# Two sets of split input tiles, filled one tile per step by ScalarE and GpSimd

## The chip, the cores and the metric

The kernel runs on one core of a Trainium2 chip. The core has five engines with an instruction stream each: TensorE (PE, matmuls into PSUM), VectorE (DVE), ScalarE (ACT), GpSimd (POOL) and SyncE (SP, which here issues nearly all transfers). They run side by side and wait for each other through semaphores only. The metric is the device time of one execution in microseconds; lower is better.

## The reference

Two cross-attention layers follow each other. `x` has 2 batches of 2048 rows with 512 columns, the context 2 batches of 128 tokens with 1024 columns.

```python
q = hidden_states @ Wq                      # (2, 2048, 1024), 16 heads of 64
k = encoder_hidden_states @ Wk
v = encoder_hidden_states @ Wv
logits = jnp.einsum('bhqd,bhkd->bhqk', q, k) * scale
logits = logits + col_bias[None, None, :, :]   # two masks on a few tokens
probs = jax.nn.softmax(logits, axis=-1)
out = jnp.einsum('bhqk,bhkd->bhqd', probs, v)
out = out.transpose(0, 2, 1, 3).reshape(B, HW, HEADS * HEAD_DIM) @ Wo + bo
out = out + residual
```

The output of the first layer is the input of the second. Everything is float32.

## The kernel before

**Split operands.** The matmuls take a reduced form of float32. To keep the accuracy each operand is split into a high part, a rounding copy, and a low part, the difference of the value and the copy. A product is then three matmuls: high times high, high times low, low times high. So each tile that goes to PE costs one copy and one subtraction on other engines first.

**Chunks and steps.** Activations lie transposed, columns on the 128 partitions. The 4096 rows of a layer are cut into 8 chunks of 512; with two layers there are 16 chunks. A chunk has 8 steps, one for each pair of heads, so there are 128 steps `k` (and ten more to drain). In step `k` PE does the logits of pair `k+1`, the second half of the logits of pair `k`, probabilities times values of pair `k-1` (line 615), an eighth of a chunk's output projection, ten steps behind (line 631, in two parts) and, at the end of the step, the query projection of pair `k+3` (line 556): 12 matmuls, four with `x_hi` and the high weights, four with `x_hi` and the low weights, four with `x_lo`. An ordinary step has 32 matmuls of 512 columns. So in step 5 of each chunk (`k % 8 == 5`) PE comes to the first projection of the next chunk and needs its split input.

**The split of the input.** SP loads the four 128x512 tiles of the next chunk into `x_f` in steps 0 to 3 (`load_x`, line 323). `x_hi` and `x_lo` exist once. They are read until the last projection of the present chunk, pair 7, at the end of step 4. Hence all of the split stands in step 5, behind a wait for `q_done`: ScalarE copies tiles 0 and 1 (line 759), GpSimd copies tiles 2 and 3 (line 1151) and subtracts tile 3 (line 1153), and DVE subtracts tiles 0 to 2 (line 946). The helpers `high_x` and `low_x` wait for a tile of a chunk by the counters of these engines.

**Other work per step.** ScalarE: the high part of q (`qa`, line 752), exponentials (line 830), high part of the probabilities (`p_hi`, 837), a copy of half of the output (844), its high part (`o_hi`, 855). GpSimd: normalise the output of pair `k-6` by the broadcast reciprocals (line 1137), low part of the probabilities (`p_lo`, two operations, line 1160), low part of the output (`o_lo`, 1144). DVE: block maxima (961), low part of q (`qb`, 953), row maxima into `mrow` (969), sums (1045), joining of the output (1059), the addition of the output projection (1067, 1072). SP: copies of `qa` and the maxima row into `qb` (lines 447, 449, 456), the broadcast `bc<-rows_d` (474), loads and stores of tiles. In 24 steps a weight slice is split as well, high part on ScalarE, low part on DVE (1083). In the first 8 steps the keys and values of the second layer are projected too, in groups (lines 669, 672 on PE; 789 on ScalarE and 1010 on DVE for the split of a group's weights).

Of the kernel before, what the change touches and what calls it, by code (L numbers as in the profile page):

```python
# [17 lines left out]
def two_cross_attentions(nc, xT, ctxT, masks, Wk0, Wk1, Wv0, Wv1, Wq0, Wq1, Wo, bo, idx, yT):  # L18
# [39 lines left out]
    with ExitStack() as ctx:  # L58
# [18 lines left out]
        x_hi = sb("x_hi", [P, XT, Q], F32R)  # L77
        x_lo = sb("x_lo", [P, XT, Q], F32R)
# [16 lines left out]
        mrow = sb("mrow", [32, 2, 32], F32R)  # L95
# [21 lines left out]
        ints = bc[:, 2, :].bitcast(I32)  # L117
        ext = tok[:, T:T + LAYERS * T].rearrange("p (l t) -> p l t", l=LAYERS)
# [49 lines left out]
        x_hi2_done = sem("x_hi2_done")  # L168
# [97 lines left out]
        def high_x(eng, c, t):  # L266
            if c == 0:
                eng.wait_ge(x_hi_done, t + 1)
            elif t < 2:
                eng.wait_ge(x_hi_done, XT + 2 * (c - 1) + t + 1)  # L270
            else:
                eng.wait_ge(x_hi2_done, 2 * (c - 1) + t - 1)

        def low_x(eng, c, t):
            if c == 0:
                eng.wait_ge(x_lo_done, t + 1)
            elif t < 3:
                eng.wait_ge(x_lo_done, XT + 3 * (c - 1) + t + 1)
            else:
                eng.wait_ge(x_lo2_done, c)  # L280
# [19 lines left out]
        def _(sp):  # L300
# [66 lines left out]
            def load_res(c, t):  # L367

                if c == TOTAL - 1:
                    low_x(sp, TOTAL - 1, 2)  # L370
                    low_x(sp, TOTAL - 1, 3)
                else:
                    sp.wait_ge(g_lo_done, GROUPS)
                    need(sp, y_out[t], 16 * c)
                src, col = x_source(c)
                sp.dma_start(res_tile(c * PAIRS + t), src[t * P:(t + 1) * P, col:col + Q]).then_inc(r_in[t], 16)
# [15 lines left out]
            for n in range(4, len(TILES)):  # L392
                w_load(n)
                l, w = TILES[n]
                if n == 11:

                    sp.wait_ge(c_lo_done, 4)
                    for t in range(XT):
                        load_x(0, t)
                if n == 8:  # L400

                    sp.wait_ge(consts, BIAS_STEPS)
                    for i, part in enumerate((m_hi, m_lo)):
                        for a in range(2):
                            sp.dma_start(sup_d[2 * a + i, :].rearrange("(r n) -> r n", n=P),
                                         part[a * MR // 2:(a + 1) * MR // 2, :].bitcast(F32)).then_inc(sup_out, 16)

# [127 lines left out]
        def _(pe):  # L535
            def project_q(k):
# [12 lines left out]
                for n in range(3 * XT):  # L549
                    wt, xx = ((wq_hi, x_hi), (wq_lo, x_hi), (wq_hi, x_lo))[n // XT]  # L550
                    t = n % XT
                    if i == 0 and n < XT:
                        high_x(pe, c, t)
                    if i == 0 and n >= 2 * XT:
                        low_x(pe, c, t)
                    mm = pe.matmul(q_bank(k)[:, :], wt[:, i, t, :], xx[:, t, :], start=(n == 0), stop=(n == 3 * XT - 1))  # L556
# [180 lines left out]
        def _(act):  # L737
# [16 lines left out]
            def split_x(c):  # L754

                need(act, q_done, PAIRS * c)
                for t in range(2 if c else XT):
                    act.wait_ge(x_in[t], 16 * (c + 1))
                    nc.scalar.copy(x_hi[:, t, :], x_f[:, t, :]).then_inc(x_hi_done, 1)

            for n, (l, w) in enumerate(TILES):
# [11 lines left out]
                if l == 0 and w == KTL + 2:  # L773
                    split_x(0)
# [92 lines left out]
            for k in STEPS:  # L867
# [4 lines left out]
                if k >= 0 and k % PAIRS == 5 and k // PAIRS < TOTAL - 1:  # L872
                    split_x(k // PAIRS + 1)
# [12 lines left out]
                if k in SLICE_OF:  # L886
                    slice_high(SLICE_OF[k])

        @block.vector  # L890
        def _(dve):
# [51 lines left out]
            def split_x(c):  # L943
                for t in range(3 if c else XT):
                    high_x(dve, c, t)
                    nc.vector.tensor_tensor(x_lo[:, t, :], x_f[:, t, :], x_hi[:, t, :], ALU.subtract).then_inc(x_lo_done, 1)  # L946
# [26 lines left out]
            for n, (l, w) in enumerate(TILES):  # L973
# [24 lines left out]
                if l == 0 and w == KTL + 2:  # L998
                    split_x(0)
# [85 lines left out]
            for k in STEPS:  # L1085
# [6 lines left out]
                if k >= 0 and k % PAIRS == 5 and k // PAIRS < TOTAL - 1:  # L1092
                    split_x(k // PAIRS + 1)
# [21 lines left out]
        def _(pool):  # L1115
# [13 lines left out]
            pool.wait_ge(consts, DVE_CONSTS)  # L1129
            for l in range(LAYERS):  # L1130
                pool.dma_start(ext_d[l, :, :], ext[EXT:P, l, :]).then_inc(ext_out, 16)
# [14 lines left out]
            def split_x(c):  # L1146

                pool.wait_ge(q_done, PAIRS * c)
                for t in range(2, XT):
                    pool.wait_ge(x_in[t], 16 * (c + 1))  # L1150
                    nc.gpsimd.tensor_copy(x_hi[:, t, :], x_f[:, t, :]).then_inc(x_hi2_done, 1)
                high_x(pool, c, 3)
                nc.gpsimd.tensor_tensor(x_lo[:, 3, :], x_f[:, 3, :], x_hi[:, 3, :], ALU.subtract).then_inc(x_lo2_done, 1)
# [8 lines left out]
            for k in STEPS:  # L1162
                if ok(k - NORM):
                    normalise(k - NORM)
                if k >= 0 and k % PAIRS == 5 and k // PAIRS < TOTAL - 1:
                    split_x(k // PAIRS + 1)
# [41 lines left out]
```

## Time and profile before

| | |
|---|---|
| median of 3 runs | 1108.36 us (1106.35 to 1112.87) |
| profiled execution, its own time | 1108.72 us |
| its span | 1106.9 us |
| PE busy | 1060.2 us, 96% |
| DVE busy | 932.7 us, 84% |
| ACT busy | 727.8 us, 66% |
| POOL busy | 713.7 us, 64% |
| granted PE clock | 0.998 of full speed |

The busy times are of one execution; the span is from its first to its last instruction and the execution's own time is 1.8 us longer. A share of busy time is an average over the whole span, and a busy engine may still be the one that is waited for in one step of eight.

### The profile page before, as it was taken

How to read it: one execution, taken by the hardware profiler on the slowest of the kernel's cores; microseconds unless marked ns; L12 is line 12 of the kernel's file. 1: busy time of each engine (PE TensorE's matmuls, PEld its weight loads, DVE VectorE, ACT ScalarE, POOL GpSimd, SP SyncE). 2: the span in 40 equal slices, each digit the busy share in tenths (PEclk: the TensorE clock that was granted, in tenths of full speed). 3: DMA queues.
4: the chain of work that ended last, by engine and by line, in shares of the span. 5: the costliest groups of instructions: out<-in, count | busy, mean ns of one | idle time of the engine just before them, and what ended most of it. 6: DMA issues, size and time to landing. Idle time of an engine off the chain costs nothing.

```text
span 1106.9 us, 17548 instructions
## 1 busy us (share of the span) xinstructions
PE 1060.2 (96%) x4960; PEld 866.1 (78%) x4960; DVE 932.7 (84%) x1470; ACT 727.8 (66%) x1260; POOL 713.7 (64%) x566
## 2 busy tenths in 40 slices
PE   6999899999999999999999999999999999999998
PEld 6889878787878887788877787787878787787867
DVE  8767789988898888889997898888898888889874
ACT  5556567766666766667766776666666666666661
POOL 2012457777676867668676767677676767667673
PEclk9999999999999999999999999999999999999999
DMA  7966556452646454354747554352537444352443
GB/s 282 331 199 210 156 156 174 113 161 79 172 107 188 139 145 119 102 163 114 215 106 210 152 167 126 99 155 79 175 100 200 120 136 129 91 164 77 139 127 97
DMA packets 101614, 165.36 MB, mean 149 GB/s; under 512 B 34192, under 2 KB 40464, under 8 KB 100368
## 3 DMA queue, kind: packets, MB, share of 16 engines
q1 hardware_dynamic: 101120, 164.19, 51.6%
q8 instruction: 42, 0.69, 0.3%
q14 instruction: 52, 0.43, 0.1%
q10 hardware_dynamic: 336, 0.02, 0.0%
q0 software_dynamic: 64, 0.03, 0.0%
HBM read 103.83 MB, written 26.28 MB: 118 GB/s over the span
## 4 chain that ended last, share of the span: by engine, by line
PE 86%; DVE 5%; issue 3%; POOL 3%; DMA 1%; ACT 1%; SPq 1%; DVEq 0%; POOLq 0%
PE bank L631 29%; PE bank L556 28%; PE bank L615 9%; PE bank L580 5%; PE bank L593 5%; DVE x_lo L946 3%; PE bank L687 2%; PE bank L672 2%; PE bank L669 2%; PE bank L695 2%; POOL p_lo L1160 1%; PE bank L603 1%; DVE o_f L1059 1%; DMA o_f<-Wk 1%; POOL o_f L1137 0%
## 5 line engine op out<-in xcount | busy, mean ns | idle before, releaser
L1160 POOL TENSOR_TENSOR p_lo<-probs,p_hi 128x512 fp32r<-128x512 f32 x256 | 334.5, 1328 | 139.1 <-ACT p_hi L837 139.1
L752 ACT CAST qa<-bank 64x512 fp32r<-64x512 f32 x256 | 148.8, 581 | 276.0 <-PE bank L556 271.1
L1137 POOL TENSOR_TENSOR o_f<-o_f,bc 128x512 f32<-128x512 f32 x128 | 166.2, 1298 | 191.5 <-DMA bc<-rows_d 191.5
L961 DVE TRANSPOSE_TENSOR_REDUCE mred<-bank 128x16 f32<-128x512 f32 x256 | 167.8, 693 | 67.3 <-PE bank L580 67.1
L631 PE MATMUL bank<-o_hi,wo_hi 128*128 128x512 f32 x512 | 210.3, 411 | 1.7 <-DVE res L1067 0.9
L631 PE MATMUL bank<-o_lo,wo_hi 128*128 128x512 f32 x512 | 200.3, 391 | 0.0
L631 PE MATMUL bank<-o_hi,wo_lo 128*128 128x512 f32 x512 | 200.1, 391 | 0.0
L953 DVE TENSOR_TENSOR qb<-bank,qa 64x512 fp32r<-64x512 f32 x256 | 171.3, 669 | 8.3 <-ACT qa L752 4.3
L1059 DVE TENSOR_TENSOR o_f<-bank,o_f 64x512 f32<-64x512 f32 x256 | 169.6, 663 | 5.3 <-ACT o_f L844 1.4
L1144 POOL TENSOR_TENSOR o_lo<-o_f,o_hi 128x512 fp32r<-128x512 f32 x124 | 165.5, 1334 | 11.1 <-ACT o_hi L855 7.3
L1045 DVE TRANSPOSE_TENSOR_REDUCE dsum<-probs 128x16 f32<-128x512 f32 x256 | 162.6, 668 | 0.3 <-ACT probs L830 0.3
L844 ACT COPY o_f<-bank 64x512 f32<-64x512 f32 x256 | 149.3, 583 | 10.5 <-POOL o_lo L1144 4.4
L556 PE MATMUL bank<-x_lo,wq_hi 128*128 128x512 f32 x512 | 141.6, 393 | 11.9 <-DVE x_lo L946 11.7
L837 ACT CAST p_hi<-probs 128x512 fp32r<-128x512 f32 x256 | 146.1, 625 | 7.0 <-PE bank L615 7.0
L830 ACT ACTIVATE probs<-bank 128x512 f32<-128x512 f32 x256 | 139.3, 596 | 10.5 <-POOL p_lo L1160 3.9
L556 PE MATMUL bank<-x_hi,wq_hi 128*128 128x512 f32 x512 | 137.4, 390 | 1.7 <-DVE qb L953 1.7
L556 PE MATMUL bank<-x_hi,wq_lo 128*128 128x512 f32 x512 | 136.9, 389 | 0.0
L556 PEld LDWEIGHTS bank<-x_lo,wq_hi 128*128 128x128 f32 x512 | 95.3, 188 | 37.2 <-DVE x_lo L946 18.4
L631 PEld LDWEIGHTS bank<-o_hi,wo_hi 128*128 128x128 f32 x512 | 96.3, 188 | 30.2 <-DVE res L1067 1.7
L556 PEld LDWEIGHTS bank<-x_hi,wq_hi 128*128 128x128 f32 x512 | 95.4, 188 | 22.0 <-issue 2.0
L631 PEld LDWEIGHTS bank<-o_lo,wo_hi 128*128 128x128 f32 x512 | 96.1, 188 | 20.9
L556 PEld LDWEIGHTS bank<-x_hi,wq_lo 128*128 128x128 f32 x512 | 96.1, 188 | 20.1
(132 smaller groups left out, 1533.2 us busy)
## 6 DMA issues: line engine op xcount, KB each, us to landing
bc<-rows_d SPq DMA_DIRECT2D x128, 256.0 KB
qa<-qa SPq DMA_DIRECT2D x128, 128.0 KB, 2.3
qb<-qa SPq DMA_DIRECT2D x128, 128.0 KB, 2.5
x_f<-x_d SPq DMA_DIRECT2D x36, 256.0 KB, 4.3
x_f<-xT SPq DMA_DIRECT2D x32, 256.0 KB, 4.1
res<-xT SPq DMA_DIRECT2D x32, 256.0 KB, 4.4
x_d<-res SPq DMA_DIRECT2D x32, 256.0 KB, 4.3
res<-x_d SPq DMA_DIRECT2D x28, 256.0 KB, 4.3
```

Source lines behind the costliest of these rows:

```text
L556: mm = pe.matmul(q_bank(k)[:, :], wt[:, i, t, :], xx[:, t, :], start=(n == 0), stop=(n == 3 * XT - 1))
L631: mm = pe.matmul(out_bank(u)[:, :], wt[:, hf, t, kk, :], oo[:, 4 * hf + kk, :], start=(kk == 0 and n == 0), stop=(kk == 3 and n == 2))
L752: nc.scalar.copy(qa[0:D, buf, h, :], q_bank(k)[h * D:(h + 1) * D, :]).then_inc(qhi_done, 1)
L837: nc.scalar.copy(p_hi[:, h, :], probs[:, h, :]).then_inc(phi_done, 1)
L844: nc.scalar.copy(o_f[h * D:(h + 1) * D, k % OBUF, :], pv_ps[h][D:P, :]).then_inc(olo_done, 1)
L953: nc.vector.tensor_tensor(qb[0:D, buf, h, :], q_bank(k)[h * D:(h + 1) * D, :], qa[0:D, buf, h, :], ALU.subtract).then_inc(qlo_done, 1)
L961: nc.vector.tensor_reduce(mred[:, buf, 16 * h:16 * h + 16], lg_ps[buf][h][:, :].rearrange("p (b q) -> p b q", q=32), AX_X, ALU.max, apply_ ...
L1045: nc.vector.tensor_reduce(dsum[:, k // 4 % 2, 32 * (k % 4) + 16 * h:32 * (k % 4) + 16 * h + 16], probs[:, h, :].rearrange("p (b q) -> p b ...
L1059: nc.vector.tensor_tensor(rows, pv_ps[h][0:D, :], rows, ALU.add).then_inc(oun_done, 1)
L1137: nc.gpsimd.tensor_tensor(o_f[:, k % OBUF, :], o_f[:, k % OBUF, :], bc[:, k % BBUF, :], ALU.mult).then_inc(on_done, 1)
L1144: nc.gpsimd.tensor_tensor(o_lo[:, i, :], o_f[:, k % OBUF, :], o_hi[:, i, :], ALU.subtract).then_inc(o_done, 1)
L1160: nc.gpsimd.tensor_tensor(p_lo[:, h, :], probs[:, h, :], p_hi[:, h, :], ALU.subtract).then_inc(plo_done, 1)
```

## The change

The split of chunk `c+1` is spread: ScalarE copies one tile at the end of each of steps 1 to 4 (`high_tile`), GpSimd subtracts one tile in each of steps 2 to 5, between the normalisation and `p_lo` (`low_tile`). Both wait only for the projections of chunk `c-1` to be done. DVE splits nothing but chunk 0. Since GpSimd may issue no transfers any more, the two stores of `ext_d` move to SP, ahead of the stores of the keys. `mrow` moves into the room of `tok`, a table that isn't read later. The wait of the last chunk's residual loads is for their own tile only.

```diff
-        x_hi = sb("x_hi", [P, XT, Q], F32R)
-        x_lo = sb("x_lo", [P, XT, Q], F32R)
+        x_hi = sb("x_hi", [P, 2, XT, Q], F32R)
+        x_lo = sb("x_lo", [P, 2, XT, Q], F32R)
...
-        mrow = sb("mrow", [32, 2, 32], F32R)
+        mrow = tok[0:32, 0:2 * 32].rearrange("r (s q) -> r s q", s=2).bitcast(F32R)
...
         def high_x(eng, c, t):
-            if c == 0:
-                eng.wait_ge(x_hi_done, t + 1)
-            elif t < 2:
-                eng.wait_ge(x_hi_done, XT + 2 * (c - 1) + t + 1)
-            else:
-                eng.wait_ge(x_hi2_done, 2 * (c - 1) + t - 1)
+            eng.wait_ge(x_hi_done, XT * c + t + 1)
...
             def load_res(c, t):
 
                 if c == TOTAL - 1:
-                    low_x(sp, TOTAL - 1, 2)
-                    low_x(sp, TOTAL - 1, 3)
+                    low_x(sp, TOTAL - 1, t)
...
+            sp.wait_ge(consts, DVE_CONSTS)
+            for l in range(LAYERS):
+                sp.dma_start(ext_d[l, :, :], ext[EXT:P, l, :]).then_inc(ext_out, 16)
...
-                    mm = pe.matmul(q_bank(k)[:, :], wt[:, i, t, :], xx[:, t, :], start=(n == 0), stop=(n == 3 * XT - 1))
+                    mm = pe.matmul(q_bank(k)[:, :], wt[:, i, t, :], xx[:, c % 2, t, :], start=(n == 0), stop=(n == 3 * XT - 1))
...
-            def split_x(c):
-
-                need(act, q_done, PAIRS * c)
-                for t in range(2 if c else XT):
-                    act.wait_ge(x_in[t], 16 * (c + 1))
-                    nc.scalar.copy(x_hi[:, t, :], x_f[:, t, :]).then_inc(x_hi_done, 1)
+            def high_tile(c, t):
+                need(act, q_done, PAIRS * (c - 1))
+                act.wait_ge(x_in[t], 16 * (c + 1))
+                nc.scalar.copy(x_hi[:, c % 2, t, :], x_f[:, t, :]).then_inc(x_hi_done, 1)
...
-                if k >= 0 and k % PAIRS == 5 and k // PAIRS < TOTAL - 1:
-                    split_x(k // PAIRS + 1)
...
+                if 1 <= k % PAIRS <= XT and k // PAIRS < TOTAL - 1:
+                    high_tile(k // PAIRS + 1, k % PAIRS - 1)
...
-            pool.wait_ge(consts, DVE_CONSTS)
-            for l in range(LAYERS):
-                pool.dma_start(ext_d[l, :, :], ext[EXT:P, l, :]).then_inc(ext_out, 16)
...
-            def split_x(c):
-
-                pool.wait_ge(q_done, PAIRS * c)
-                for t in range(2, XT):
-                    pool.wait_ge(x_in[t], 16 * (c + 1))
-                    nc.gpsimd.tensor_copy(x_hi[:, t, :], x_f[:, t, :]).then_inc(x_hi2_done, 1)
-                high_x(pool, c, 3)
-                nc.gpsimd.tensor_tensor(x_lo[:, 3, :], x_f[:, 3, :], x_hi[:, 3, :], ALU.subtract).then_inc(x_lo2_done, 1)
+            def low_tile(c, t):
+                need(pool, q_done, PAIRS * (c - 1))
+                high_x(pool, c, t)
+                nc.gpsimd.tensor_tensor(x_lo[:, c % 2, t, :], x_f[:, t, :], x_hi[:, c % 2, t, :], ALU.subtract)\
+                  .then_inc(x_lo2_done, 1)
...
-                if k >= 0 and k % PAIRS == 5 and k // PAIRS < TOTAL - 1:
-                    split_x(k // PAIRS + 1)
+                if 2 <= k % PAIRS <= XT + 1 and k // PAIRS < TOTAL - 1:
+                    low_tile(k // PAIRS + 1, k % PAIRS - 2)
...
-    nc = bacc.Bacc("TRN2", target_bir_lowering=False, num_devices=1)
+    nc = bacc.Bacc("TRN2", target_bir_lowering=False, num_devices=1, dynamic_dma_scratch_size=256)
```

GpSimd, chunk 3, from step 4 into step 6, before: `o_f<-o_f,bc` is the normalisation that opens a step, the `CAST` and the `x_lo` are the split for chunk 4.

```order
L1160 TENSOR_TENSOR p_lo<-probs,p_hi 128x512 x2
L1144 TENSOR_TENSOR o_lo<-o_f,o_hi 128x512
L1137 TENSOR_TENSOR o_f<-o_f,bc 128x512
L1151 CAST x_hi<-x_f 128x512 x2
L1153 TENSOR_TENSOR x_lo<-x_f,x_hi 128x512
L1160 TENSOR_TENSOR p_lo<-probs,p_hi 128x512 x2
L1144 TENSOR_TENSOR o_lo<-o_f,o_hi 128x512
L1137 TENSOR_TENSOR o_f<-o_f,bc 128x512
```

The same engine now, from step 1 of that chunk into step 3; steps 4 and 5 are like step 2.

```order
L1146 TENSOR_TENSOR p_lo<-probs,p_hi 128x512 x2
L1133 TENSOR_TENSOR o_lo<-o_f,o_hi 128x512
L1126 TENSOR_TENSOR o_f<-o_f,bc 128x512
L1138 TENSOR_TENSOR x_lo<-x_f,x_hi 128x512
L1146 TENSOR_TENSOR p_lo<-probs,p_hi 128x512 x2
L1133 TENSOR_TENSOR o_lo<-o_f,o_hi 128x512
L1126 TENSOR_TENSOR o_f<-o_f,bc 128x512
L1138 TENSOR_TENSOR x_lo<-x_f,x_hi 128x512
L1146 TENSOR_TENSOR p_lo<-probs,p_hi 128x512 x2
```

Two copies and a subtraction that stood together in step 5 are gone, and one subtraction stands between the normalisation and `p_lo` in each of four steps.

VectorE, chunk 3, step 5, before: `mrow` are the row maxima, `dsum` the sums of the probabilities, `o_f<-bank,o_f` the joining of the output that PE's values product waits for.

```order
L953 TENSOR_TENSOR qb<-bank,qa 64x512 x2
L969 TENSOR_REDUCE mrow<-bank 32x32
L946 TENSOR_TENSOR x_lo<-x_f,x_hi 128x512 x3
L1045 TENSOR_REDUCE dsum<-probs 128x16 x2
L1059 TENSOR_TENSOR o_f<-bank,o_f 64x512 x2
```

And now, at the same place, where `tok` is the new room of `mrow`:

```order
L947 TENSOR_TENSOR qb<-bank,qa 64x512 x2
L963 TENSOR_REDUCE tok<-bank 32x32
L1039 TENSOR_REDUCE dsum<-probs 128x16 x2
L1053 TENSOR_TENSOR o_f<-bank,o_f 64x512 x2
L1061 SCALAR_TENSOR_TENSOR res<-bank,bo_s,res 128x512
```

The three subtractions are gone, and the sums follow the row maxima directly.

## Rows read from the trace of the kernel before

**Rows 1.** Table of waits, TensorE: total us, times, longest us.
```profile
PE bank L556 <- DVE x_lo L946: 11.7, 11, 1.2
...
PE bank L615 <- DVE o_f L1059: 8.9, 11, 0.9
PE bank L672 <- DVE o_lo L1020: 1.9, 1, 1.9
```

**Rows 2.** Chain of waits, whole span: start us, length us, what.
```profile
193.76 2.72 PE bank L556 x12
...
202.59 2.74 PE bank L556 x12
...
698.39 2.72 PE bank L556 x12
...
720.72 2.72 PE bank L556 x12
...
735.48 2.72 PE bank L556 x12
...
743.02 2.72 PE bank L556 x12
749.27 2.15 DVE x_lo L946 x2
752.10 1.76 DVE x_lo L946
760.48 2.72 PE bank L556 x12
...
1010.46 2.72 PE bank L556 x12
```

**Rows 3.** Chain of waits at the change of layers, 590 to 640 us.
```profile
601.29 2.73 PE bank L556 x12
...
609.58 4.77 DMA qb<-mrow
...
620.13 2.72 PE bank L556 x12
```

**Rows 4.** Timelines of VectorE, then ScalarE, 103 to 152 us: start, length, engine, line.
```profile
123.27 2.47 DVE L946 TENSOR_TENSOR x_lo<-x_f,x_hi 128x512 fp32r<-128x512 f32 x3
...
128.27 3.38 DVE L1010 TENSOR_TENSOR wo_lo<-res,wo_hi 128x2048 fp32r<-128x2048 f32 x1
...
124.95 1.91 ACT L789 CAST wo_hi<-res 128x2048 fp32r<-128x2048 f32 x1 [2.13 <-DMA res<-Wv]
```

**Rows 5.** Timeline of GpSimd, 484 to 512 us; in brackets the idle time before.
```profile
484.32 2.54 POOL L1160 TENSOR_TENSOR p_lo<-probs,p_hi 128x512 fp32r<-128x512 f32 x2 [0.54 <-ACT p_hi L837]
486.82 1.31 POOL L1144 TENSOR_TENSOR o_lo<-o_f,o_hi 128x512 fp32r<-128x512 f32 x1
489.86 1.30 POOL L1137 TENSOR_TENSOR o_f<-o_f,bc 128x512 f32<-128x512 f32 x1 [1.73 <-DMA bc<-rows_d]
491.70 2.54 POOL L1160 TENSOR_TENSOR p_lo<-probs,p_hi 128x512 fp32r<-128x512 f32 x2 [0.55 <-ACT p_hi L837]
```

**Rows 6.** Instructions of tile x_lo: ns min/median/max, first and last start us.
```profile
L946 DVE TENSOR_TENSOR x_lo<-x_f,x_hi x49: 669/1430/1779, 38.4 to 1002.1; 128x512 fp32r<-128x512 f32 x49
L1153 POOL TENSOR_TENSOR x_lo<-x_f,x_hi x15: 1288/1300/3204, 120.2 to 998.6; 128x512 fp32r<-128x512 f32 x15
```

**Rows 7.** Timeline of ScalarE, 484 to 512 us.
```profile
488.76 1.19 ACT L752 CAST qa<-bank 64x512 fp32r<-64x512 f32 x2 [2.20 <-PE bank L556]
489.97 1.09 ACT L830 ACTIVATE probs<-bank 128x512 f32<-128x512 f32 x2
```

**Rows 8.** Instructions of tile x_hi, the copies on ScalarE.
```profile
L759 ACT CAST x_hi<-x_f x34: 611/620/633, 35.8 to 998.2; 128x512 fp32r<-128x512 f32 x34
```

**Rows 9.** Timeline of SyncE's issues, 484 to 512 us.
```profile
486.27 0.44 SPq L323 DMA_DIRECT2D x_f<-xT  x1
```

**Rows 10.** Page, DMA issues: count, KB each, median us to landing.
```profile
x_f<-xT SPq DMA_DIRECT2D x32, 256.0 KB, 4.1
```

More of the change, by code:

```diff
@@ L167, in two_cross_attentions @@
         x_lo_done = sem("x_lo_done")
-        x_hi2_done = sem("x_hi2_done")
         x_lo2_done = sem("x_lo2_done")
@@ L276, in low_x @@
                 eng.wait_ge(x_lo_done, t + 1)
-            elif t < 3:
-                eng.wait_ge(x_lo_done, XT + 3 * (c - 1) + t + 1)
             else:
-                eng.wait_ge(x_lo2_done, c)
+                eng.wait_ge(x_lo2_done, XT * (c - 1) + t + 1)
         TAIL = LAST - 4
@@ L773, in _ @@
                 if l == 0 and w == KTL + 2:
-                    split_x(0)
+                    for t in range(XT):
+                        high_tile(0, t)
                 if l == 0 and w == KTL + 3:
@@ L941, in indicators, with split_x @@
                                                     op0=ALU.mult, op1=ALU.add))
-            def split_x(c):
-                for t in range(3 if c else XT):
-                    high_x(dve, c, t)
-                    nc.vector.tensor_tensor(x_lo[:, t, :], x_f[:, t, :], x_hi[:, t, :], ALU.subtract).then_inc(x_lo_done, 1)
+            def split_x():
+                for t in range(XT):
+                    high_x(dve, 0, t)
+                    nc.vector.tensor_tensor(x_lo[:, 0, t, :], x_f[:, t, :], x_hi[:, 0, t, :], ALU.subtract).then_inc(x_lo_done, 1)
             def q_lo(k):
@@ L998, in _ @@
                 if l == 0 and w == KTL + 2:
-                    split_x(0)
+                    split_x()
                 if l == 0 and w == KTL + 3:
@@ L1144, in o_low @@
                 nc.gpsimd.tensor_tensor(o_lo[:, i, :], o_f[:, k % OBUF, :], o_hi[:, i, :], ALU.subtract).then_inc(o_done, 1)
-            def split_x(c):
-                pool.wait_ge(q_done, PAIRS * c)
-                for t in range(2, XT):
-                    pool.wait_ge(x_in[t], 16 * (c + 1))
-                    nc.gpsimd.tensor_copy(x_hi[:, t, :], x_f[:, t, :]).then_inc(x_hi2_done, 1)
-                high_x(pool, c, 3)
-                nc.gpsimd.tensor_tensor(x_lo[:, 3, :], x_f[:, 3, :], x_hi[:, 3, :], ALU.subtract).then_inc(x_lo2_done, 1)
+            def low_tile(c, t):
[3 more added lines that the diff above has]
+                  .then_inc(x_lo2_done, 1)
             def probs_low(k):
@@ L1164, in _ @@
                     normalise(k - NORM)
-                if k >= 0 and k % PAIRS == 5 and k // PAIRS < TOTAL - 1:
-                    split_x(k // PAIRS + 1)
+                if 2 <= k % PAIRS <= XT + 1 and k // PAIRS < TOTAL - 1:
+                    low_tile(k // PAIRS + 1, k % PAIRS - 2)
                 if ok(k):
```

## The prediction

> **What bounds the kernel now.** I read the table of waits of PE first, then the chain of waits, then each engine's timeline around one step. The table says that PE, which is busy 96% of the span, waits rarely; the largest item of the steady part is the split of the next chunk's input on DVE: 11 waits for `x_lo` of 11.7 us in all, and 11 of 8.9 us for `o_f`, another DVE result [rows 1]. These gaps alone undercount, because matmuls restart slowly and short gaps are left out. The chain of waits tells the length of steps better: the 12-matmul projection of q (line 556) stands once at the end of every step. In chunk 11 the steps last 7.38 to 7.54 us: from 698.39 to 743.02 there are six, 44.63 us [rows 2]. The two around the chunk's border, 743.02 to 760.48, last 17.46 us, where two ordinary ones (720.72 to 735.48) last 14.76: 2.70 us lost. Inside stand DVE's `x_lo` pieces of 2.15 and 1.76 us: PE has finished the first eight products of the new chunk and waits for the low halves. So the kernel is bound by PE in seven steps of eight and by the split in the eighth.
>
> **What the split costs in all.** A clean chunk is 44.63 + 14.76 = 59.39 us. From 202.59 to 1010.46, the same place of chunks 2 and 15, there are 13 chunks and 807.87 us [rows 2]; 13 x 59.39 is 772.07, so 35.8 us are lost. Of these the two steps 601.29 to 620.13 at the layer change have 18.84 against 14.92, 3.9 us, for the transfer `qb<-mrow` of 4.77 us [rows 3]; the change doesn't touch that. Left: 31.9 us for 13 borders. The border into chunk 2 lies ahead of this stretch: 193.76 to 202.59 is 8.83, or 1.45 over an ordinary 7.38. The border into chunk 1 lies in the part where the second layer's keys are projected: DVE's three `x_lo` (2.47 us) stand ahead of the group split of 3.38 us [rows 4], on which PE's wait of 1.9 us for `o_lo` at line 1020 depends [rows 1]. With the three gone, ScalarE's half of the group split becomes the later one; it ends at 124.95 + 1.91 = 126.86, 1.4 us before DVE starts its half now [rows 4]. So 1.4 us are sure, and as DVE's half then also starts ahead of a GpSimd product that slows it, I take the whole wait of 1.9. Sum: 31.9 + 1.45 + 1.9 = 35.2 us.
>
> **The change, part by part.**
> *DVE* loses three subtractions in each of 15 chunks; nothing is added. They took 669 to 1779 ns each [rows 6]: at the fast end where DVE has the memory port alone, at the slow end where GpSimd is in a 128x512 operation. That is the whole border loss, and it is the term that I count.
> *GpSimd* loses two copies and one subtraction per chunk, all in one step, and gets four subtractions, one in each of steps 2 to 5. A subtraction has a median of 1300 ns, at most 3204 [rows 6]. In an ordinary step it does `p_lo` 2.54, `o_lo` 1.31 and the product 1.30 us, waits 1.73 us for the broadcast and 0.55 us for `p_hi` [rows 5]. The tile goes between the product and `p_lo`: the product of 489.86 ends at 491.16, the tile at 492.46, and `p_lo`, now at 491.70, starts 0.76 us later. Who waits for that: ScalarE's exponentials of the next step and PE's second half of probabilities times values. `p_lo` of the step before ends at 484.32 + 2.54 = 486.86, the exponentials start at 489.97 [rows 5, 7]: 3.1 us of cover, 2.3 left. `o_lo` then ends at 486.82 + 1.31 + 0.76 = 488.89, still 1.0 us ahead of the next broadcast at 489.86, so the lateness isn't carried to the next step. Cost 0. If the cover were gone, it would be 0.76 us in each of 60 steps, 46 us.
> *ScalarE* loses two copies in step 5 and gets four, one at the end of steps 1 to 4, 620 ns each [rows 8]. Behind each is `qa` of the next step, which waits 2.20 us for PE today [rows 7]; 1.6 us stay. The copy also waits for its transfer: SP issues the load of a tile at 486.27 for 0.44 us [rows 9] and it lands a median of 4.1 us later [rows 10], about 490.8; ScalarE reaches the copy one step on, at the start of its idle time, 488.76 + 7.4 - 2.2 = 494.0. So 3.2 us in hand, and 2.2 of idle behind that. Cost 0; the gain of the two copies less in step 5 is nothing either, since ScalarE is idle there too.
> *Waits for q_done* are eased: the split of a chunk needs only the projections of the chunk before the last, long done. That is what lets it spread over four steps.
> *SP* gets two small stores of the indicator rows at the start, which GpSimd issued; GpSimd has nothing else to do then. Each issue costs SP about what the load of rows 9 does, 0.44 us: at worst 0.9 us on the key stores behind them, at best 0 as the queue waits for its sources anyway. I take 0. In exchange, GpSimd may have no software transfer left, which I count as 0.
> *Slices.* 12 of the 24 weight slices that DVE splits fall into steps with a GpSimd tile. They are of the form of `x_lo` and can be pushed from 669 to 1779 ns [rows 6]: between 0 and 12 x 1.1 = 13 us. Today they already meet GpSimd operations, which fill 70% of a step; I take 1 us.
> *mrow* in the room of `tok`: same reads and writes, 0.
>
> The row shows DVE's and GpSimd's operations on SBUF slowing each other, 669 against 1779 ns and 1300 against 3204. The Trainium skill, SBUF — State Buffer, section on the two sides of the memory, says that the pair of ports is an exclusive lock and that the loser waits for the whole instruction; it holds for DVE operations with two SBUF inputs. By that the change removes 45 lock holders on DVE and leaves only the slices, since DVE's other operations there read PSUM or a single operand. The skill's GPSIMD Engine Reference, section Engine selection, speaks against the change: two-input operations are about twice as slow there. The rows agree (1300 against 669), and by that alone the split gets 45 x 0.63 = 28 us dearer in engine time; the sum above holds that this time lies in idle slots.
>
> **Sum.** 35.2 - 1 = 34.2 us off the profiled execution's 1108.72: 1074.5. The median of the runs shown is 1108.36, 0.4 lower, which I leave out. The steps should all be 7.4 to 7.5 us.
>
> **Rivals.**
> *A: the border keeps part of its loss.* Steps 5 and 6 of a chunk also issue the mask rows and, every fourth chunk, the keys; with the split gone these transfers meet `qa`, `mrow` and the broadcast more closely in time. For it: the 3.9 us at the layer change are of this sort [rows 3]. Against it: of the 17.46 us in rows 2 everything above the ordinary length stands beside `x_lo` and its follower. Price: 1 us for each of 15 borders, 1074.5 + 15 = 1090.
> *B: slower; the shared port makes GpSimd the bound.* Place: the tile between product and `p_lo`. If the new subtractions met DVE as the old did at worst, 3.20 instead of 1.30 us, and each pair of `p_lo` lengthened by 0.9, a GpSimd step would last 1.30 + 3.20 + 3.44 + 1.31 = 9.25 us against 7.38. Four such steps pile up three overruns of 1.87, and the fourth `p_lo` is 5.6 + 1.9 + 0.76 + 0.9 = 9.2 us late, 6.1 over the 3.1 us of cover; 15 x 6.1 = 91 less 34 gained: 1165. It decides from 34 / 15 = 2.3 us uncovered per chunk, a GpSimd step of some 8.3 us. Against it: the long ones were all beside DVE's `x_lo`, which is gone.
> *C: it doesn't do what it says.* The copies wait for their tiles, in ScalarE's order ahead of `qa` and the exponentials. Needed: a landing more than 3.2 + 2.2 = 5.4 us later than today, 9.5 us instead of 4.1, in most chunks. Price: to cancel the gain it takes 2.3 us at each chunk, so 1108, no change. Against it: nothing is moved on the queue ahead of these loads.
>
> **How the numbers follow.** Forecast 0.84, A 0.08, B 0.04, C 0.04. Within 0.5% (1103 to 1114) is what a measurement can't tell from no change. Faster: forecast and A, 0.92; same: C, 0.04; slower: B, 0.04. The forecast's own range is 1071 to 1080: 3 us better if the layer change relaxes too, 5 worse if slices cost 4 and the start 1. Toward A I stretch it to 1083; at the low end 1070.5.
>
> **What would show it.** Right: PE's waits for `x_lo` and for `o_f` are gone; the q projections stand 7.4 to 7.5 us apart over all borders; DVE is busy some 60 to 70 us less, GpSimd 10 to 40 us more with its tiles at 1.3 us and its wait for `p_hi` vanished in four steps of eight; ScalarE's wait for PE shrinks. Wrong: PE waits for `p_lo`, GpSimd tiles of 2 us and more, ScalarE waits for `x_f` transfers, or border steps still of 8 us or more.

## The result, and the profile after

The changed kernel takes 1072.76 us (median of 4 runs, 1070.78 to 1074.13) where the kernel before takes 1108.72 (4 runs, 1106.35 to 1112.87): a ratio of 0.966, 95% interval 0.9621 to 0.9699, so 36 us or 3.4% faster. 1074.5 was forecast, with 1070.5 to 1083. On another chip it was 1074.3 against 1110.5, 0.968 (0.9659 to 0.9704). The profiled execution took 1072.86 us, its span is 1071.1.

The page's first part, busy time, share and instructions of each engine of the changed kernel:

```profile
PE 1049.3 (98%) x4960; PEld 867.1 (81%) x4960; DVE 876.3 (82%) x1425; ACT 742.5 (69%) x1290; POOL 732.3 (68%) x579
```

PE is now busy 98% of the span. Against the kernel before DVE lost 56 us of busy time, GpSimd gained 19 and ScalarE 15.

The table of waits of PE in the changed kernel (total us, times, longest us), which answers to [rows 1]:

```profile
PE bank L682 <- DVE o_lo L975: 8.4, 1, 8.4
PE bank L575 <- DMA qa<-qa: 2.9, 3, 1.4
PE bank L588 <- issue: 1.8, 4, 0.7
PE bank L575 <- ACT qa L747: 1.7, 1, 1.7
PE bank L551 <- DVE qb L947: 1.6, 2, 1.0
PE bank L610 <- DVE o_f L1053: 0.6, 1, 0.6
```

The wait for `x_lo` (11.7 us) is gone and that for `o_f` has fallen from 8.9 to 0.6 us. The longest item left is one wait of 8.4 us in the start of the program. What remains is small: 2.9 us for transfers of q, 1.7 us for `qa`, 1.6 for `qb`, and gaps without a named cause.

The chain of waits of the changed kernel, in the whole-span view (start us, length us, what). The first and the last line are the same places as 202.59 and 1010.46 in [rows 2]:

```profile
195.99 2.72 PE bank L551 x12
...
733.40 2.72 PE bank L551 x12
740.78 2.72 PE bank L551 x12
...
974.72 2.72 PE bank L551 x12
```

and, for the steps up to the border into chunk 11, in the view of 700 to 760 us:

```profile
711.09 2.72 PE bank L551 x12
...
718.63 2.72 PE bank L551 x12
...
726.02 2.72 PE bank L551 x12
```

The first projection of chunk 11 now stands at 726.02. The two steps around this border, from 718.63 to 733.40, last 14.77 us, like any other two, where the kernel before took 17.46 between 743.02 and 760.48 [rows 2]. The other border steps, 7.8 to 10.8 us before, have gone to 7.4 in the same way, and the one into chunk 1 is at 10.4 like its neighbours in that part. From 195.99 to 974.72 there are again 13 chunks: 778.73 us where the kernel before needs 807.87, and a clean chunk of 59.39 us taken 13 times is 772.07. So 6.7 us are lost there now, against 35.8: 3.0 in chunk 12, 2.5 in chunk 8, 0.8 in chunk 11 and 0.4 in chunk 4, none of it at a border.

GpSimd's timeline: a step with a tile, the product of the next, and `p_lo` of a step without a tile (start, length, line, count, in brackets the idle time before), answering to [rows 5]:

```profile
475.29 1.29 POOL L1126 TENSOR_TENSOR o_f<-o_f,bc 128x512 f32<-128x512 f32 x1 [1.74 <-DMA bc<-rows_d]
476.54 1.30 POOL L1138 TENSOR_TENSOR x_lo<-x_f,x_hi 128x512 fp32r<-128x512 f32 x1
477.79 2.56 POOL L1146 TENSOR_TENSOR p_lo<-probs,p_hi 128x512 fp32r<-128x512 f32 x2
480.31 1.29 POOL L1133 TENSOR_TENSOR o_lo<-o_f,o_hi 128x512 fp32r<-128x512 f32 x1
481.94 1.29 POOL L1126 TENSOR_TENSOR o_f<-o_f,bc 128x512 f32<-128x512 f32 x1 [0.34 <-DMA bc<-rows_d]
...
491.67 2.54 POOL L1146 TENSOR_TENSOR p_lo<-probs,p_hi 128x512 fp32r<-128x512 f32 x2 [0.59 <-ACT p_hi L831]
```

The tile `x_lo` stands between the product and `p_lo`, and `p_lo` follows without a gap, where it waited 0.55 us for `p_hi` before. Where there is no tile (491.67) that wait is back. The product still waits for its broadcast (0.34 and 1.74 us; 1.03 and 1.54 in other steps), so no lateness is carried from step to step here.

The instructions of tile `x_lo` in the changed kernel (ns min/median/max), answering to [rows 6]:

```profile
L1138 POOL TENSOR_TENSOR x_lo<-x_f,x_hi x60: 1283/1294/2271, 85.7 to 964.5; 128x512 fp32r<-128x512 f32 x60
```

These are 60 subtractions of 1294 ns in the median. The longest, 2271 ns, starts at 115.86 us, in the part where the second layer's keys are projected.

ScalarE's timeline, the copy of a tile and the `qa` of the next step; last a `qa` with no copy ahead of it, answering to [rows 7]:

```profile
478.88 0.62 ACT L752 CAST x_hi<-x_f 128x512 fp32r<-128x512 f32 x1
481.33 1.19 ACT L747 CAST qa<-bank 64x512 fp32r<-64x512 f32 x2 [1.83 <-PE bank L551]
...
488.73 1.19 ACT L747 CAST qa<-bank 64x512 fp32r<-64x512 f32 x2 [2.21 <-PE bank L551]
```

1.83 us are left of the wait behind the copy (1.68 in steps without denominators), 2.21 where there is no copy: the copy of 0.62 us has gone into idle time.

### The profile page after: what moved, and what is told of

It is laid out like the page before. It is cut to its first block, busy times and chain, and to the rows that moved or that the text cites. A ratio compares the mean times of both kernels' runs of the same rounds, so it can differ in the third digit from the quotient of the medians.

```text
span 1071.1 us, 17626 instructions
## 1 busy us (share of the span) xinstructions
PE 1049.3 (98%) x4960; PEld 867.1 (81%) x4960; DVE 876.3 (82%) x1425; ACT 742.5 (69%) x1290; POOL 732.3 (68%) x579
## 4 chain that ended last, share of the span: by engine, by line
PE 93%; DMA 2%; POOL 1%; SPq 1%; DVE 1%; issue 1%; ACT 1%; POOLq 0%; DVEq 0%
PE bank L626 31%; PE bank L551 31%; PE bank L610 10%; PE bank L575 5%; PE bank L588 5%; PE bank L682 2%; DMA qa<-qa 2%; PE bank L667 2%; PE bank L664 2%; PE bank L690 2%; PE bank L598 1%; POOL p_lo L1146 1%; SPq L460 0%; PE bank L618 0%; ACT qa L747 0%
## 5 line engine op out<-in xcount | busy, mean ns | idle before, releaser
L1146 POOL TENSOR_TENSOR p_lo<-probs,p_hi 128x512 fp32r<-128x512 f32 x256 | 326.0, 1294 | 122.4 <-ACT p_hi L831 122.3
L551 PE MATMUL bank<-x_lo,wq_hi 128*128 128x512 f32 x512 | 136.9, 389 | 0.0
```

What stands on the lines that cost most here:

```text
L551: mm = pe.matmul(q_bank(k)[:, :], wt[:, i, t, :], xx[:, c % 2, t, :], start=(n == 0), stop=(n == 3 * XT - 1))
L1146: nc.gpsimd.tensor_tensor(p_lo[:, h, :], probs[:, h, :], p_hi[:, h, :], ALU.subtract).then_inc(plo_done, 1)
```

## The experiments

All were timed beside the kernel before on the same chip. The kernel before was at 1107.9 us in the first group (19 runs, beside the two sets in step 5, the side edits, the subtraction on VectorE and the three subtractions), 1110.5 in the third (7, beside the three copies, the loads on ScalarE's queue and the changed kernel unaltered, whose execution gives its second trace), and 1108.7 in the second (13, beside the rest). The groups ran on different chips, so kernels of different groups that differ by 1 or 2 us aren't told apart.

**Two sets, but the whole split still in step 5.** It separates the room from the place of the work. On the kernel before, with the side edits of the change:

```diff
-        x_hi = sb("x_hi", [P, XT, Q], F32R)
-        x_lo = sb("x_lo", [P, XT, Q], F32R)
+        x_hi = sb("x_hi", [P, 2, XT, Q], F32R)
+        x_lo = sb("x_lo", [P, 2, XT, Q], F32R)
...
-                need(act, q_done, PAIRS * c)
+                need(act, q_done, PAIRS * (c - 1))
...
-                pool.wait_ge(q_done, PAIRS * c)
+                need(pool, q_done, PAIRS * (c - 1))
```

> The kernel before with two sets of split tiles and the eased wait for q_done, but the whole split still in step 5 on the same engines and in the same order. Theory (the place in the engines' programs makes the loss): the border steps last as before, 2.4 us over on average, and the time stays near 1108 (1104 to 1112). Rival (the single set and its wait make the loss): the borders are clean and the time is near 1075.

Measured: 1107.5 us, ratio 0.9996 (0.9961 to 1.0032). PE's table of waits in this kernel:

```profile
PE bank L560 <- DVE x_lo L950: 14.1, 13, 1.2
PE bank L619 <- DVE o_f L1063: 11.1, 13, 0.9
```

The waits are those of the kernel before, even some more (this execution took 1113.6 us). So neither the second set nor the eased wait is worth anything by itself; they only allow the work to leave step 5. The trace of the kernel before fits: of the copies that stand behind the wait for `q_done`, ScalarE's never had it idle, and GpSimd's had it idle for the projection once, 5.1 us in the first chunk.

**The side edits alone.** The kernel before with the small descriptor area, `mrow` in the room of `tok` and the stores of the indicator rows from SP:

```diff
-        mrow = sb("mrow", [32, 2, 32], F32R)
+        mrow = tok[0:32, 0:2 * 32].rearrange("r (s q) -> r s q", s=2).bitcast(F32R)
...
-            pool.wait_ge(consts, DVE_CONSTS)
-            for l in range(LAYERS):
-                pool.dma_start(ext_d[l, :, :], ext[EXT:P, l, :]).then_inc(ext_out, 16)
+            sp.wait_ge(consts, DVE_CONSTS)
+            for l in range(LAYERS):
+                sp.dma_start(ext_d[l, :, :], ext[EXT:P, l, :]).then_inc(ext_out, 16)
```

> The kernel before with only the side edits: the small descriptor area, mrow in the room of tok, the two stores of the indicator rows from SP. Theory: none of them stands on the path, 1108 within 3 us; the start of the first q projection moves by 0 to 0.9 us. Rival (a part of the 36 us comes from them, for instance because GpSimd issues no transfers): 1100 or less.

Measured: 1107.3 us, ratio 1.0006 (0.9976 to 1.0036): no effect that is larger than 0.4%.

**The spread subtraction on VectorE.** The changed kernel with `low_tile` called in DVE's loop behind `full_max`, not in GpSimd's:

```diff
-                nc.gpsimd.tensor_tensor(x_lo[:, c % 2, t, :], x_f[:, t, :], x_hi[:, c % 2, t, :], ALU.subtract)\
...
+                nc.vector.tensor_tensor(x_lo[:, c % 2, t, :], x_f[:, t, :], x_hi[:, c % 2, t, :], ALU.subtract)\
```

> The changed kernel, but the low tile of steps 2 to 5 is subtracted by DVE behind the row maxima instead of by GpSimd. DVE has 1.2 us idle in an ordinary step and some 2 us of cover for o_f. Theory (spreading is what counts, the engine only as far as the port is concerned): if the tiles take 0.67 us, 1073; if they meet GpSimd and take 1.78, each of four steps overruns by about 0.6 and the time is 1080 to 1090. I expect 1080. Rival (DVE must be relieved for any gain): 1095 or more, as DVE's border load is only spread.

Measured: 1075.5 us, ratio 0.9720 (0.9679 to 0.9761). The tile's line in this kernel:

```profile
L945 DVE TENSOR_TENSOR x_lo<-x_f,x_hi x60: 687/1290/1520, 92.4 to 968.3; 128x512 fp32r<-128x512 f32 x60
```

The subtraction on DVE has a median of 1290 ns, and only 6 of the 60 took less than 0.8 us, so nearly all meet GpSimd's operations; but none reaches 1.78 us, and the steps stay at 7.38 to 7.54 us but for four of chunk 1, 7.8 to 8.1 us, where weight slices are split as well, and single ones in chunks 4, 8 and 12, as in the changed kernel. By the times the engine decided 1 to 3 us, if anything, and moving the split out of step 5, a tile per step, decided the rest. The rival that DVE had to be relieved is out. Whether a tile per step is needed, or whether the whole split in one earlier step would do, no run tells.

**GpSimd's tile two and three times.** These measure the cover that the forecast put at 3.1 us. The subtraction is repeated, with a wait between:

```diff
-                nc.gpsimd.tensor_tensor(x_lo[:, c % 2, t, :], x_f[:, t, :], x_hi[:, c % 2, t, :], ALU.subtract)\
-                  .then_inc(x_lo2_done, 1)
+                for again in range(3):
+                    last = again == 2
+                    nc.gpsimd.tensor_tensor(x_lo[:, c % 2, t, :], x_f[:, t, :], x_hi[:, c % 2, t, :], ALU.subtract)\
+                      .then_inc(x_lo2_done if last else again_p, 1)
+                    if not last:
+                        count[0] += 1
+                        pool.wait_ge(again_p, count[0])
```

> The changed kernel with each GpSimd tile subtraction of steps 2 to 5 done three times. A GpSimd step is then 9.05 us against 7.38. Theory of the cover (3.1 us for p_lo, lateness carried on when a step overruns): the fourth p_lo is 3 x 1.67 + 0.76 + 2.6 = 8.4 us late, 5.3 beyond the cover, 15 x 5.3 = 79 us: about 1152. Rival (GpSimd's added time is simply serial with PE): 60 x 2.6 = 156 us more, 1229. Rival (GpSimd is off the path whatever it does): 1073.

Measured: 1143.8 us, ratio 1.0335 (1.0286 to 1.0383), 70 to 71 us over the changed kernel where 79 were worked out. PE's waits in it:

```profile
PE bank L611 <- POOL p_lo L1154: 31.8, 58, 0.7
PE bank L552 <- POOL x_lo L1143: 9.5, 14, 1.0
```

PE waits for `p_lo` 58 times, and for the tile itself 14 times in 15 chunks. The cover was reckoned up to ScalarE's exponentials, and these wait as well; who waited for `p_lo` in this kernel (us, times):

```profile
  ACT probs L825: 61.6, 53
```

In chunks 2 to 14 the steps behind the tiles last mostly 7.5 to 7.9, then some 9.1, 8.85 and 8.95 us: the first is nearly covered, the others overrun, as the sum had it.

> The changed kernel with each GpSimd tile subtraction of steps 2 to 5 done twice. A GpSimd step is then 7.75 us against 7.38. Theory of the cover (3.1 us): the fourth p_lo is 3 x 0.37 + 0.76 + 1.3 = 3.2 us late, at the edge of the cover: 0 to 0.3 us per chunk, 1073 to 1078. With three subtractions the same sum gave 1152 where 1143.8 was measured, so the edge should if anything be on the free side. Rival (time in proportion to the overrun): 0.37 x 60 = 22 us, 1095. Rival (half of what three cost): 1108.

Measured: 1078.9 us, ratio 0.9728 (0.9666 to 0.9790): 0.9 over the upper end of what was expected, and 4.6 to 6.1 over the changed kernel. GpSimd's timeline in it, with three rows of two neighbouring steps:

```profile
409.80 2.54 POOL L1154 TENSOR_TENSOR p_lo<-probs,p_hi 128x512 fp32r<-128x512 f32 x2
...
414.79 2.68 POOL L1143 TENSOR_TENSOR x_lo<-x_f,x_hi 128x512 fp32r<-128x512 f32 x2
417.43 2.54 POOL L1154 TENSOR_TENSOR p_lo<-probs,p_hi 128x512 fp32r<-128x512 f32 x2
```

A GpSimd step with two tiles lasts 7.63 us (409.80 to 417.43) and not 7.75, and GpSimd has no wait left; yet in chunks 2 to 6 PE's steps stay at 7.38 to 7.54, but for one of 7.73 in chunk 4 that the changed kernel has too (7.82). The cover of `p_lo` holds. What this kernel takes longer lies in chunk 1 (four steps of 7.9 to 8.2 us, with weight slices), in two steps of 7.7 and 8.1 us of chunk 7, at the end of its weight slices, and at the change of layers, where PE's clock was halved for 3.4 us (below). The rivals, 1095 and 1108, are out.

**The tile behind `p_lo`.** Only the order of two calls on GpSimd:

```diff
-                if 2 <= k % PAIRS <= XT + 1 and k // PAIRS < TOTAL - 1:
-                    low_tile(k // PAIRS + 1, k % PAIRS - 2)
                 if ok(k):
                     probs_low(k)
+                if 2 <= k % PAIRS <= XT + 1 and k // PAIRS < TOTAL - 1:
+                    low_tile(k // PAIRS + 1, k % PAIRS - 2)
```

> The changed kernel with GpSimd's tile subtraction behind p_lo instead of ahead of it. Theory: p_lo is no longer late, but its lateness was covered, and the tile is needed only at the end of step 5; o_lo is then late by 1.3 us with some 4 us of cover: 1073, no difference to the changed kernel. Rival (p_lo is close to the path somewhere, for instance at the layer change): 1 to 3 us faster.

Measured: 1075.4 us (1073.11 to 1076.15), ratio 0.9693 (0.9631 to 0.9754). Not faster, and not told apart from the changed kernel's 1072.8 and 1074.3. The place of the tile within a step makes no difference that these runs could show.

**ScalarE's copy three and five times.** The same test for ScalarE:

```diff
-                nc.scalar.copy(x_hi[:, c % 2, t, :], x_f[:, t, :]).then_inc(x_hi_done, 1)
+                for again in range(1 if c == 0 else 5):
+                    last = c == 0 or again == 4
+                    nc.scalar.copy(x_hi[:, c % 2, t, :], x_f[:, t, :]).then_inc(x_hi_done if last else again_a, 1)
```

> The changed kernel with ScalarE's copy of each tile in steps 1 to 4 done five times, 2.5 us more of ScalarE work in each of 60 steps. In an ordinary step with a tile ScalarE waits 1.68 us for the projection behind the copy, so qa is 0.8 us late and the lateness grows by that in each of four steps, to 3.3 us. Theory (its consumers, the transfer of qa and the logits of the next step, have some 3 us of cover): 0 to 1 us per chunk, 1073 to 1088. Rival (ScalarE's idle time is all the cover there is): 60 x 0.8 = 49 us, 1122.

Measured: 1114.2 us, ratio 1.0088 (1.0052 to 1.0125). The expectation missed by far: 40 to 41 us over the changed kernel, where at most 15 were expected. PE's waits and then ScalarE's timeline in this kernel:

```profile
PE bank L599 <- ACT probs L832: 18.8, 29, 1.5
PE bank L619 <- ACT probs L832: 12.5, 16, 1.2
```

```profile
475.67 3.23 ACT L757 CAST x_hi<-x_f 128x512 fp32r<-128x512 f32 x5
478.93 1.19 ACT L748 CAST qa<-bank 64x512 fp32r<-64x512 f32 x2
480.14 1.09 ACT L832 ACTIVATE probs<-bank 128x512 f32<-128x512 f32 x2
...
484.02 3.23 ACT L757 CAST x_hi<-x_f 128x512 fp32r<-128x512 f32 x5
487.27 1.19 ACT L748 CAST qa<-bank 64x512 fp32r<-64x512 f32 x2
```

PE waits no longer for q's transfers than in the changed kernel (2.0 us), though it is their cover that I had reckoned, but for the exponentials behind it on ScalarE: the transposition at line 599 needs the logits' bank, which the exponentials set free. A ScalarE step is 8.35 us with five copies (475.67 to 484.02), 0.97 more than PE's 7.38. Steps of a chunk are late by 0.8, 1.1 and 0.65 us, together 2.6, and 15 chunks make 39 us of it. Of the lateness of four steps, 3.3 us by the expectation, only some 0.7 is covered (an estimate, from 3.3 and 2.6).

> The changed kernel with ScalarE's copy of each tile done three times, 1.24 us more in each of 60 steps; its idle time behind one copy is 1.68. Theory (idle time covers it whole, and the cover behind it, for the exponentials, is only some 0.6 us per chunk, which is why five copies cost 41 us): no overrun, 1073. Rival (cost in proportion to the added work, 41 us for four copies more): 20 us, 1093.

Measured: 1075.7 us (1074.82 to 1076.64), ratio 0.9690 (0.9666 to 0.9715), beside 1074.3 for the unaltered kernel in the same group. Three copies fit into the idle time, and the steps of chunks 3 to 7 are all at 7.38 to 7.54 but one of 7.86. So what ScalarE can take here is a matter of its idle time, with a thin cover behind it; a price in proportion, 1093, is out.

**What chunks 8 and 12 lose, 5.5 us together.** The chain of waits of the changed kernel at the step where chunk 12 loses most:

```profile
823.25 2.73 PE bank L551 x12
...
827.22 8.18 DMA qa<-qa
...
841.17 2.72 PE bank L551 x12
```

Between the two q projections there are 17.92 us for two steps of 14.92. The transfer `qa<-qa`, 128 KB, takes 8.18 us from issue to landing; the median of its kind is 2.4. SP has just issued loads of the next input, of the residual and of new keys. Chunk 8 loses its 2.5 us while new keys are loaded too; the profile puts PE's wait of 1.7 us there down to ScalarE's `qa`, and in the second trace of the changed kernel, where the wait is 2.4 us, to the load `ka<-kl_d`. Two kernels tried to take the small transfers out from behind the large ones. The first issues q's transfers of pairs 2 to 7 of chunks 4, 8 and 12, where new keys come, from ScalarE:

```diff
+                if on_act(k):
+                    act.wait_ge(qhi_done, 2 * k + 2)
+                    act.dma_start(qa[D:EXT, buf, :, :].bitcast(F32), qa[0:HALF, buf, :, :].bitcast(F32)).then_inc(dupa_in[buf], 16)
+                    need(act, lg_done, 2 * (k - 2) + 2)
+                    act.dma_start(qb[D:EXT, buf, :, :].bitcast(F32), qa[HALF:D, buf, :, :].bitcast(F32)).then_inc(dupb_in[buf], 16)
```

> The changed kernel, but for pairs 2 to 7 of chunks 4, 8 and 12 (where new keys and values are loaded) the two transfers of q are issued from ScalarE's queue right behind the copies of qa. In the trace of the changed kernel PE waits there for such a transfer (8.18 us in chunk 12) and the border and middle steps of chunks 8 and 12 lose 5.4 us. Theory (they stand behind the 1 MB of loads in SyncE's own queue): the loss goes, 1068. Rival (all queues share the same engines, bandwidth is what lacks): 1073. Rival (the issue time of 1.1 us on ScalarE costs more): 1075 or more.

Measured: 1077.2 us, ratio 0.9711 (0.9649 to 0.9773): if anything slower than the changed kernel. ScalarE in chunk 12:

```profile
837.50 1.19 ACT L752 CAST qa<-bank 64x512 fp32r<-64x512 f32 x2 [0.61 <-PE bank L556]
838.71 0.51 ACTq L755 DMA_DIRECT2D qa<-qa  x1
839.27 0.60 ACTq L757 DMA_DIRECT2D qb<-qa  x1
839.99 1.09 ACT L834 ACTIVATE probs<-bank 128x512 f32<-128x512 f32 x2 [1.31 <-issue]
```

The issues hold up the exponentials by 1.31 us in each such step, and these are what ScalarE is waited for, as above. The steps of 9.7 and 9.8 us are gone, but in each of the three chunks six steps or more of 7.6 to 8.4 us stand in their place, in chunk 4 too, which had lost only 0.4 us. The second kernel leaves these transfers alone and issues the loads of keys and values from ScalarE at the end of its steps:

```diff
-                        if at < 2:
-                            load_k(new, half, (ka, kb)[at])
-                        else:
-                            load_v(new, half)
+                        if at < 2:
+                            loads[0](new, half, (ka, kb)[at], act)
+                        else:
+                            loads[2](new, half, act)
```

> The changed kernel, but the loads of new keys and values (for chunks 4, 8 and 12) are issued from ScalarE's queue at the end of its steps instead of from SyncE's. Theory (the small transfers of q and the row maxima stood behind these large ones in SyncE's queue, and ScalarE has 1.7 to 2.2 us idle where it issues): the 5 us that chunks 8 and 12 lose go, 1068 to 1070. Rival (the 16 engines are full whatever the queue): 1073. Rival (as with the transfers of q on ScalarE, its exponentials come late): 1075 or more.

> The changed kernel unaltered, beside the next one on the same chip, so that the two can be compared: 1072 to 1075 us.

Measured: 1077.9 us (1076.95 to 1079.03) against 1074.3 (1073.67 to 1076.71) for the unaltered kernel in the same group. PE's waits with the loads on ScalarE's queue:

```profile
PE bank L583 <- issue: 6.7, 10, 2.2
PE bank L570 <- DMA qa<-qa: 3.2, 3, 2.1
```

Around the change to chunk 8 there are now steps of 9.9, 8.1 and 10.4 us, no better. Another queue doesn't help these small transfers. A look at the 16 DMA engines while such a transfer is under way says why: first in the changed kernel (the 8.18 us above), then in the kernel with the loads on ScalarE's queue (a `qa<-qa` that took 8.16 us):

```profile
core 0: us, PE busy (x) PEld busy (x) DVE busy (x) ACT busy (x) POOL busy (x), PEclk, DMA share, GB/s
827.22:835.40 8.18, 6.85 (x31) 5.21 (x29) 5.17 (x9) 5.69 (x10) 6.29 (x5) 1.00 0.95 211
593.06:601.20 8.14, 6.13 (x28) 4.66 (x26) 6.61 (x10) 6.21 (x11) 7.54 (x6) 1.00 1.02 226
```

The DMA share, the mean busy share of these engines, is 0.95 and 1.02 over these stretches, where it is 0.35 in the step behind the first (841 to 848 us). So the DMA engines are nearly full there, whichever queue the loads stand in. Whether the loss goes when these loads are spread over more steps wasn't tried. No version faster than the changed kernel was found.

## Why the prediction was right, point by point

**The bound.** That PE was bound in seven steps of eight and by the split in the eighth holds: with the split out of step 5 the border steps are ordinary ones, also where DVE subtracts the tiles, and with two sets but the split left in place nothing changes. Not all steps are 7.4 to 7.5 us, as was forecast, though: six in chunks 4, 8, 11 and 12 last 7.6 to 9.8.

**The main term, 31.9 us for 13 borders.** Between the same places 29.1 us went. The borders gave 31.1, all that they could; the missing 0.8 was never theirs but lay in two steps elsewhere. 2.0 us of them were lost again elsewhere: chunk 12 loses 3.0 us where it lost 0.4, chunk 11 0.8, and chunk 8, with the change of layers, 2.5 instead of 3.9. In chunk 12 a transfer of q is waited for, behind new keys, as shown above; in chunk 11, where no keys are loaded, one that took 5.74 us behind SP's stores of the reciprocals. This looks like rival A in small, with the transfers meeting more closely, but no run shows that the change made it: the second trace of the changed kernel loses 2.2 us in chunk 12 and 4.4 in chunk 8, 1.7 of these by a halved clock. The rival priced 15; the borders themselves gave nothing to it.

**The border into chunk 2, 1.45 us.** It went.

**The border into chunk 1, 1.9 us.** This is the term that was mis-sized. From 11.54 and 14.09 us the two steps went to 10.41 each, 4.8 us. 1.9 of it is the wait that was counted. 1.7 is a halving of PE's clock right behind that wait, told below. The other 1.1 lies a step earlier, where the transfer of a weight group, `res<-Wv`, took 8.7 us before and 6.9 now. In the second trace of the changed kernel the two steps took 10.4 us each as well. What the term was made of is borne out: ScalarE's half of the group split is now the later one, and DVE's half follows it with 2.29 us instead of 3.38. In the two kernels of the first two experiments the same two steps took 23.1 us each and not 25.6, so half of what this border gave in the pair of traces is scatter of a single one.

**Slices, -1 us.** DVE's 24 slice subtractions did take 1.0 us more (27.2 instead of 26.2), but PE doesn't see it: its steps with slices are as before or ordinary ones, apart from the transfers. The two experiments that load GpSimd or DVE more do lose there (7.8 to 8.2 us in chunk 1), so the place was the right one to look at, and the cover of DVE holds for one tile.

**GpSimd, cost 0.** `p_lo` was to start 0.76 us late. In the 60 steps with a tile it starts 0.14 to 2.3 us behind the end of the first half of `p_hi`, 0.6 in the median, where 0.14 is the usual: some 0.45 us late. The 3.1 us of cover are borne out by the three subtractions, 71 us by a sum that gave 79, and by the two, which cost nothing in ordinary steps and some 5 us in all, at the upper edge of the 0 to 5 that the sum gave. Rival B, the slower one, is thus a real mechanism that starts where a GpSimd step passes PE's 7.38 by more than it can carry, and one tile per step, 6.45 us, is well below. The long subtractions of 3.2 us have gone with DVE's `x_lo`. With the tile on DVE instead the collision is back, at 1290 ns in the median for an operation of 687 at the least. By the lock rule of the Trainium skill that the prediction cites (SBUF — State Buffer, section on the two sides of the memory) this was to be expected, since the subtraction reads two operands in SBUF, and these traces agree.

**ScalarE, cost 0.** Right, but for a reason that was only half told: it rested on idle time of 2.2 us, and that is what counts. The cover that I took to lie behind it was that of `qa`; the nearer one is that of the exponentials and far thinner. With the one copy nothing hangs on it.

**Rival C.** In the changed kernel's trace ScalarE never stands idle for the transfer of a tile ahead of its copy.

**SP and the side edits, cost 0.** The side edits alone gave 1.0006.

**The marks in the profile.** DVE lost 56 us of busy time and not 60 to 70. The 45 subtractions had it busy for 57.2 us, 1.27 each, where the median of 1.43 would make 64; the slices took back 1.0. GpSimd gained 19, within 10 to 40.

**What was luck.** The mechanism is the one that was forecast, but that the sum of 34.2 came within 2 us of the traces' 35.8 is in part luck: 2.9 us too little at the border into chunk 1, 1.7 of them a halved clock in the single trace before, and 1.0 too much for slices stand against 2.0 and 0.8 of the main term that didn't come.

## What to carry to other kernels

Where the busiest engine has one longer step in every so many, look for the work that its buffer forces into that step. The second buffer alone was worth nothing here; what paid was to give the work to steps in which the helper engines wait anyway, a piece per step, and a piece that fitted the idle time ahead of the next wait cost nothing even on a slower engine. To find out how much an engine can still take, put the same piece in twice or more and look at whom the bound engine then waits for: here it was another result than the one reckoned with. And before a transfer is moved to another engine's queue, count its issue time against the results that stand behind it there.

## What the runs showed of the hardware

**The clock after a short idle time.** The kernel before at its border into chunk 1, by stretches (columns in the first line, PEclk is the granted clock as a share of full speed):

```profile
core 0: us, PE busy (x) PEld busy (x) DVE busy (x) ACT busy (x) POOL busy (x), PEclk, DMA share, GB/s
130.00:132.40 2.40, 0.46 (x3) 0.06 (x2) 2.40 (x3) 2.38 (x5) 0.78 (x1) 1.00 0.01 3
132.40:134.00 1.60, 1.59 (x10) 1.60 (x11) 1.60 (x3) 0.79 (x2) 1.60 (x2) 0.72 0.80 148
134.00:136.00 2.00, 2.00 (x11) 2.00 (x11) 0.74 (x2) 0.00 (x0) 0.14 (x1) 0.50 0.96 377
136.00:138.00 2.00, 2.00 (x17) 2.00 (x16) 0.85 (x3) 0.66 (x1) 0.00 (x0) 0.87 0.50 160
```

PE was busy 0.46 of 2.40 us, and then got half the clock, 1.2 in place of 2.4 GHz, for 3.4 us; the lines of 0.72, 0.50 and 0.87 add up to that. At half speed 3.4 us do the work of 1.7, so it cost 1.7 us. The kernel with two subtractions shows the same at its change of layers:

```profile
598.00:602.60 4.60, 2.98 (x12) 1.81 (x11) 3.59 (x5) 1.90 (x4) 4.60 (x4) 1.00 0.87 164
602.70:606.10 3.40, 3.40 (x8) 2.72 (x9) 2.03 (x4) 1.55 (x3) 1.65 (x3) 0.50 1.06 292
```

Five more such places, in the traces of four other runs, read alike: the granted clock was 0.50 for 3.4 us right behind a wait or several of PE. One of them is the changed kernel's own: its first trace has no halving before the last instruction, but its second has one at the change of layers, behind a wait of 2.4 us for new keys (`ka<-kl_d`). Not each short wait is followed by one: in the first experiment PE waited 1.2 and 0.7 us at the border into chunk 1, in the second 2.0, at a clock of 1.00 throughout. So it can't be put into a sum beforehand; but a wait of about 2 us may cost nearly twice its length, as the first place here did.

**Scatter.** The 32 runs of the kernel before in the first two groups of experiments lie between 1096.1 and 1116.3 us, the changed kernel's 8 between 1070.8 and 1076.7. The border steps of the kernel before come in two kinds in one trace: 7.8 to 8.8 us where DVE's three subtractions took 669 to 674 ns each and GpSimd's one beside them 2984 to 3204, and 9.6 to 10.8 where DVE's last two took 1751 to 1779 and GpSimd's 1288 to 1610. The traces of the first two experiments, whose borders are the same, show the same two kinds, the short ones up to 9.0 us and the long ones up to 11.2, and the spans follow: 4, 4 and 2 short ones of 14 in spans of 1106.9, 1105.6 and 1111.7 us. Which engine comes first at each border would thus explain most of the scatter; that is argued from three traces, not shown by a run.
